# Context cross-attention of an eight-core perceiver kernel: latents repeated in their chunk, norm floors kept beside the key sums, loads reordered, and GpSimd's filter products spread differently

### What is the reference?

```python
ctx = layernorm(context) * gx + bx          # the mask removes padded rows
lat = layernorm(x) * gl + bl
q = rmsnorm(lat @ Wq.T, qn)                 # per head
k, v = split(concat([ctx @ Wkv.T, lat @ Wlkv.T], axis=1))
k = rmsnorm(k, kn)
out = softmax(8.0 * q @ k.T + mask) @ v @ Wo.T + bo
x = x + out
```

```python
K[d, l] = 2 * Re(sum_n dC[d, n] * exp(dtA[d, n] * l))    # 128 x 64 taps
p = top32_softmax(scores)                                # others are zero
ctx_text = mean_heads(p) @ v
x_mod = FiLM(x, ctx_text);  y = causal_conv(x_mod, K) + D_skip * x_mod
```

### What was edited?

The latents are copied by ACT into the second half of their chunk, so that the masking matmul and its row fall away. The floor of a key sum is written beside the sum (`sf`), so the maximum of the two becomes a reduction. The maximum over keys is kept and transposed in bf16, and its transpose and broadcast stand inside the key matmuls of the batch after next. SP's queue is reordered, DVE's filter denominator (`dve_den`) moves from layer 0 to layer 4, products 1 and 2 of the S4D filter stay ahead of layer 6, and products 3 and 4 move into layer 9. There the 1/z scaling of the fold matrix for the first tile moves from DVE to ACT.

```diff
@@ layer 0, buffers and loads
-    floor = [late.take(NCH + 1)[0:KP] for _ in range(3)]
+    sf = [late.take(4 * (NCH + 1)).rearrange("p (c h two) -> p c h two", h=2, two=2)[0:KP] for _ in range(3)]
-    mxp, mq = late.take(P)[0:KP], late.take(1)
+    mxp, mq = late.take(2 * P, BF16)[0:KP, 0:P], late.take(4, BF16)[:, 0:1]
         load_rows(e, 0)
+        e.wait_ge(setup["x_in"].sem, setup["x_in"](16))
         load_T(e, 0)
+        e.wait_ge(rows_in[0].sem, 16)
+        load_rows(e, 1)
         e.dma_start(g.w["l0x"][:, first:], g.a["l0x"][:, first:]).then_inc(f["l0_w_late"].sem, 16)
-        load_rows(e, 1)
         load_rows(e, 2)
+        e.wait_ge(f["l0_mask"].sem, f["l0_mask"](1))
+        load_mask(e, 0)
@@ in the loop of SP
+            if b >= 2 and b + RB - 2 < B:
+                e.wait_ge(f["o_mm"].sem, f["o_mm"](b - 1))
+                load_rows(e, b + RB - 2)
             if 1 <= b <= 3:
                 name = ("l0a", "l0f", "l1x")[b - 1]
                 e.dma_start(g.w[name], g.a[name]).then_inc(g.w_in[name].sem, 16)
-            if b >= 2 and b + RB - 2 < B:
-                e.wait_ge(f["o_mm"].sem, f["o_mm"](b - 1))
-                load_rows(e, b + RB - 2)
@@ POOL
-        p.memset(latT, 0.0).then_inc(f["l0_lat_zero"].sem, 1)
         own_context()
         key_fold(0)
+        own_low()
         scaled(0)
@@ DVE, key sums
-            v.tensor_tensor(ksum, ksum, floor[b % 3][:, :, None].to_broadcast([KP, NCH + 1, 2]), ALU.max)...
+            v.tensor_reduce(ksum, sf[b % 3], AX.X, ALU.max)...
@@ DVE, start: q_max now stands after row_stats(1) alone, row_variances(3) after key_max(0)
@@ DVE, layer 0
-                g.s4["dve_den"](e)
@@ ACT
+        a.activation(latT[:, :, S:], latT[:, :, 0:S], ACT.Copy).then_inc(f["l0_lat2"].sem, 1)
@@ PE, scores, maxima
-                    t.matmul(o, latT[:, b, :], wlat[:, b, :], start=True, stop=False)
-                    m = t.matmul(o, padrow, g.ones[0:1, :], start=False, stop=True)
+                    m = t.matmul(o, latT[:, b, :], wlat[:, b, :], start=True, stop=True)
-            t.transpose(misc[:, 0:KP], mxp, g.ident[0:KP, 0:KP])...
+            t.matmul(misc[:, 0:KP], mxp, g.ident_bf[0:KP, 0:KP], start=True, stop=True)...
-            max_T(b)
             if b + 2 < B:
-                keys(b + 2)
-            if b == B - 2:
-                values(0)
-            max_bcast(b)
+                keys(b + 2, {1: lambda: max_T(b), 3: lambda: max_bcast(b)})
+            else:
+                max_T(b)
+                if b == B - 2:
+                    values(0)
+                max_bcast(b)
@@ layers 4, 5 and 6
+        g.s4["dve_den"](e)                      # DVE, layer 4, behind its layer norm
-        g.s4["pool_products"](e, range(0, 5))
+        g.s4["pool_products"](e, range(0, 1))
+        if layer == 6:
+            e.wait_ge(ln1["ready"].sem, ln1["ready"](1))
+            g.s4["pool_products"](e, range(1, 3))
@@ layer 9, POOL
-        g.s4["pool_products"](e, range(5, 8))
+        g.s4["pool_products"](e, range(3, 8))
@@ layer 9, ACT (k == 0, ahead of its wait for the filter)
+                e.wait_ge(f["k_inv"].sem, f["k_inv"](1))
+                ln(s.activation(sel[0], g.fold, ACT.Copy, scale=zi[0]))
+                s.activation(unsel[0], sel[0], ACT.Copy, scale=-1.0).then_inc(f["k_sel_act"].sem, 1)
@@ layer 9, DVE (k == 1, r == 0)
-                    finish(0)                   # reciprocal and two scalings of g.fold
+                    inverse_sum(0).then_inc(f["k_inv"].sem, 1)
@@ layer 9, DVE, later: 1/H is applied once
-        v.tensor_copy(c1, g.ps[0:DC, 6, 0:S]).then_inc(f["k_c1_sb"].sem, 1)
+        v.tensor_scalar(c1, g.ps[0:DC, 6, 0:S], 1.0 / H, None, ALU.mult).then_inc(f["k_c1_sb"].sem, 1)
```

More of the change, by code:

```diff
@@ L230, in pool_late @@
         ln(p.memset(g.cT_hi[96:97, :], 1.0))
-        ln(p.tensor_copy(g.ident_bf, g.ident))
         ln(p.tensor_copy(g.tmask, g.t8))
@@ L355, in layer_l0_cross @@
     kinv = [late.take(2 * (NCH + 1)).rearrange("p (c h) -> p c h", h=2)[0:KP] for _ in range(2)]
-    mxp, mq = late.take(P)[0:KP], late.take(1)
+    mxp, mq = late.take(2 * P, BF16)[0:KP, 0:P], late.take(4, BF16)[:, 0:1]
+    late.take(1)
     mrow = late.take(P)[0:KP]
@@ L359, in layer_l0_cross @@
     zsel, zlat = late.take(S), late.take(CW)
-    padrow = late.take(KP)[0:1]
     maskf = tmp.take(KEYS)[0:B]
@@ L369, in layer_l0_cross @@
     first_norm = layernorm(g, g.x, lat, nt=NT, out_T=latT[:, :, 0:S], gain=g.col("l0x_gl"), shift=g.col("l0x_bl"), bank=4, again=True, between=lambda e: (row_stats(e, 0), row_variances(e, 0)))
-    f = flags(g, l0_own=1, l0_zero=1, l0_pool_w=1, l0_w_late=16, l0_lat_zero=1, l0_mask=1, l0_bo=1,
+    f = flags(g, l0_own=1, l0_zero=1, l0_pool_w=1, l0_w_late=16, l0_mask=1, l0_bo=1,
               c_var=B, c_std=B, c_stdT=B, c_stdT_sb=B, c_scaled=B, k_mm=NKS * B, k_sq=NKS * B, k_fold=B, k_sum=B, k_inv=B,
@@ L373, in layer_l0_cross @@
     f = steps(g, f, rows_T="l0_wT l0_latT", products="q_mm q_ss l0_F l0_F_lat l0_o0 l0_o1 l0_o2 l0_y1 l0_y2", dve_step="q_max q_ready l0_F_dve l0_norm0 l0_norm1 l0_norm2",
-              act_step="l0_wmean l0_wcentred l0_w_act q_sq l0_latr q_inv l0_F_act")
+              act_step="l0_wmean l0_wcentred l0_w_act q_sq l0_latr l0_lat2 q_inv l0_F_act")
     f.update(flags(g, x_done=1))
@@ L448, in sp @@
                 e.dma_start(g.w[name], g.a[name]).then_inc(g.w_in[name].sem, 16)
-            if b >= 2 and b + RB - 2 < B:
-                e.wait_ge(f["o_mm"].sem, f["o_mm"](b - 1))
-                load_rows(e, b + RB - 2)
     def pool(e):
         ln, p = g.link["pool"], nc.gpsimd
-        p.memset(latT, 0.0).then_inc(f["l0_lat_zero"].sem, 1)
-        e.wait_ge(f["l0_lat_zero"].sem, f["l0_lat_zero"](1))
-        ln = g.link["pool"]
         ln(p.memset(avT, 0.0))
@@ L464, in pool @@
         ln(p.memset(wall[DC:DC + 2, :, :], 1.0))
-        ln(p.memset(padrow, MASKED))
         for i in range(3):
-            ln(p.memset(floor[i][:, LAT:LAT + 1], 64.0e-16))
+            ln(p.memset(sf[i][:, LAT, :, 1], 64.0e-16))
         ln(p.memset(lnfloor, LN_FLOOR))
-        p.memset(padrow[:, 0:S], 0.0).then_inc(f["l0_zero"].sem, 1)
+        p.tensor_copy(g.ident_bf, g.ident).then_inc(f["l0_zero"].sem, 1)
         e.wait_ge(f["l0_zero"].sem, f["l0_zero"](1))
@@ L515, in own_context, with own_low @@
             ln(p.tensor_copy(g.cT_hi[0:DC, :], ctxT[0][0:DC, :]))
+        def own_low():
             p.tensor_tensor(g.cT_lo, ctxT[0][0:DC, :], g.cT_hi[0:DC, :], ALU.subtract).then_inc(f["l0_own"].sem, 1)
@@ L549, in key_sums @@
                 e.wait_ge(f["k_inv"].sem, f["k_inv"](b))
-            ln(v.tensor_reduce(ksum, ksq[b % 2].rearrange("p c (h d) -> p c h d", h=2)[:, :, :, 0:32], AX.X, ALU.add))
-            v.tensor_tensor(ksum, ksum, floor[b % 3][:, :, None].to_broadcast([KP, NCH + 1, 2]), ALU.max).then_inc(f["k_sum"].sem, 1)
+            ln(v.tensor_reduce(sf[b % 3][:, :, :, 0], ksq[b % 2].rearrange("p c (h d) -> p c h d", h=2)[:, :, :, 0:32], AX.X, ALU.add))
+            v.tensor_reduce(ksum, sf[b % 3], AX.X, ALU.max).then_inc(f["k_sum"].sem, 1)
             e.wait_ge(f["k_sum"].sem, f["k_sum"](b + 1))
@@ L555, in dve @@
         e.wait_ge(f["l0_zero"].sem, f["l0_zero"](1))
-        variances(1)
+        row_stats(e, 1)
         e.wait_ge(f["q_ss"].sem, f["q_ss"](1))
         v.tensor_scalar(qinv, g.ps[:, 3, :], 64.0e-16, None, ALU.max).then_inc(f["q_max"].sem, 1)
-        row_stats(e, 2)
+        row_variances(e, 1)
         e.wait_ge(f["q_inv"].sem, f["q_inv"](1))
         v.scalar_tensor_tensor(out=qn, in0=g.ps[:, 2, :], scalar=qfac, in1=qinv, op0=ALU.mult, op1=ALU.mult).then_inc(f["q_ready"].sem, 1)
-        row_variances(e, 2)
+        variances(2)
         e.wait_ge(f["l0_F"].sem, f["l0_F"](1))
@@ L568, in dve @@
         i.then_inc(f["l0_F_dve"].sem, 1)
+        key_sums(0)
         row_stats(e, 3)
-        key_sums(0)
-        row_variances(e, 3)
         def scores(b, j):
@@ L600, in dve @@
             key_max(b)
+            if b == 0:
+                row_variances(e, 3)
             if b + 1 < B:
@@ L663, in deviations @@
             ln(a.activation(lnv, mv.rearrange("p (c two) -> p c two", two=2)[:, :, 1], ACT.Ln, bias=g.eps5[0:KP, :]))
-            a.activation(floor[b % 3][:, 0:NCH], lnv, ACT.Exp, bias=lnfloor[0:KP, :])
+            a.activation(sf[b % 3][:, 0:NCH, :, 1], lnv[:, :, None].to_broadcast([KP, NCH, 2]), ACT.Exp, bias=lnfloor[0:KP, :])
             a.activation(std, lnv, ACT.Exp, scale=0.5)
@@ L709, in act @@
         deviations_T(0)
-        e.wait_ge(f["l0_mask"].sem, f["l0_mask"](1))
-        load_mask(e, 0)
         e.wait_ge(f["q_mm"].sem, f["q_mm"](1))
@@ L715, in act @@
         a.activation(latr[0:S, :, :], g.ps[0:S, 4:6, :].rearrange("p a (b d) -> p (a b) d", d=D), ACT.Copy).then_inc(f["l0_latr"].sem, 1)
-        deviations(1)
+        a.activation(latT[:, :, S:], latT[:, :, 0:S], ACT.Copy).then_inc(f["l0_lat2"].sem, 1)
```

(38 more changed lines are left out.)

### What did one profiled run look like?

One profiled execution on the slowest core, in us unless ns is written; L12 is line 12 of the kernel. 1 busy time (PEld: TensorE's weight loads), 2 busy tenths in 40 slices (PEclk: granted clock), 3 DMA queues, 4 the chain that ended last, 5 costly groups with the idle time before them and its releaser, 6 DMA issues.

```text
span 444.0 us, 7721 instructions; the slowest of 8 cores (439.7 to 444.0 us)
## 1 busy us (share of the span) xinstructions
PE 391.5 (88%) x2910; PEld 276.3 (62%) x2930; DVE 292.2 (66%) x733; ACT 192.9 (43%) x397; POOL 222.5 (50%) x248
## 2 busy tenths in 40 slices
PE   2898999999889897999999998989998836898887
PEld 1577999898745543578886464678874313674444
DVE  2988998889868865565634524756346499936463
ACT  3544454442438744275561443465643341114531
POOL 6955978778590030044446999954332169302000
PEclk9999999999999996999999999999999977999999
DMA  6747866000000000989300000000004000460000
GB/s 154 221 119 226 247 190 224 3 3 1 0 1 0 0 2 0 326 289 321 142 1 3 0 1 1 0 1 1 1 0 156 0 0 1 139 241 0 1 2 3
DMA packets 5798, 33.59 MB, mean 76 GB/s; under 512 B 1233, under 2 KB 2050, under 8 KB 4994
## 3 DMA queue, kind: packets, MB, share of 16 engines
q1 hardware_dynamic: 4992, 32.97, 23.2%
q10 hardware_dynamic: 770, 0.13, 0.2%
HBM read 32.96 MB, written 0.03 MB: 74 GB/s over the span
## 4 chain that ended last, share of the span: by engine, by line
PE 52%; DVE 28%; ACT 8%; DMA 4%; issue 4%; POOL 1%; SPq 1%; ACTq 0%; DVEq 0%; POOLq 0%
PE banks L245 6%; DMA room<-in_ctx_rows 4%; DVE room L2613 3%; PE banks L800 3%; PE banks L865 3%; DVE room L2608 3%; PE banks L1611 3%; PE banks L1627 2%; PE banks L1631 2%; PE banks L1628 2%; PE banks L839 2%; PE banks L1612 2%; PE banks L1613 2%; PE banks L1590 2%; PE banks L1902 2%
## 5 line engine op out<-in xcount | busy, mean ns | idle before, releaser
L245 PE MATMUL banks<-ctx_hi 128*128 128x512 bf16 x390 | 101.7, 392 | 13.0 <-DVE room L2613 11.0
L1429 POOL TENSOR_TENSOR room<-room 128x768 bf16<-128x768 f32 (+1 forms) x24 | 40.6, 1693 | 65.9 <-ACT room L1468 39.9
L245 PEld LDWEIGHTS banks<-ctx_hi 128*128 128x128 bf16 x410 | 39.8, 104 | 51.2 <-issue 15.6
L1491 DVE TENSOR_REDUCE room<-banks 128x1 f32<-128x512 f32 x64 | 34.8, 584 | 20.7 <-PE banks L1590 20.1
L1467 ACT ACTIVATE room<-banks 128x768 bf16<-128x768 f32 (+1 forms) x32 | 27.7, 865 | 29.4 <-PE banks L1613 25.8
L506 POOL TENSOR_TENSOR room<-room 128x1792 f32<-128x1792 f32 x7 | 23.5, 3358 | 14.5 <-ACT room L696 14.5
L1611 PE MATMUL banks<-room,ctxT_hi 97*128 97x256 bf16 x104 | 28.5, 274 | 0.0
L1612 PE MATMUL banks<-room,ctxT_hi 96*128 96x256 bf16 x104 | 28.4, 273 | 0.0
L1613 PE MATMUL banks<-room,ctxT_lo 96*128 96x256 bf16 x104 | 28.1, 270 | 0.0
L1468 ACT ACTIVATE room<-banks 128x768 f32<-128x768 f32 (+1 forms) x32 | 27.5, 860 | 0.0
L589 DVE TENSOR_REDUCE room<-room 128x128 f32<-128x1792 f32 x8 | 26.6, 3328 | 0.3
(11 more groups left out here) (583 smaller groups left out, 904.7 us busy)
## 6 DMA issues: line engine op xcount, KB each, us to landing
room<-in_moe SPq DMA_DIRECT2D x1, 6144.0 KB, 31.5
room<-in_ctx_rows SPq DMA_DIRECT2D x9, 637.0 KB, 6.8
room<-in_ctx_T SPq DMA_DIRECT2D x8, 624.0 KB, 6.5
room<-in_moe SPq DMA_DIRECT2D x1, 4100.0 KB, 15.8
room<-in_l1s SPq DMA_DIRECT2D x1, 2048.0 KB, 9.8
room<-in_l1x SPq DMA_DIRECT2D x1, 1920.0 KB, 12.2
room<-in_l2x SPq DMA_DIRECT2D x1, 1920.0 KB, 35.5
room<-in_moe_b SPq DMA_DIRECT2D x1, 1024.0 KB, 6.8
```

What stands on the lines that cost most here:

```text
L245: g.nc.tensor.matmul(g.ps[:, bank, :], rows[:, 0:P], rows[:, 0:BANK], start=True, stop=True)
L1429: eng.tensor_tensor(pl[k % 3][:, 0:n, :], pf[k % 2][:, 0:n, :], ph[k % 3][:, 0:n, :], ALU.subtract).then_inc(sem, 1)
L1491: v.tensor_reduce(pm[:, u // 4, u % 4:u % 4 + 1], unit_bank(b, u)[:, 0:n], AX.X, ALU.max).then_inc(f["x_red"].sem, 1)
```

### How long did it take before?

| what | value |
|---|---|
| time, median of 3 (lowest to highest) | 447.0 us (445.55 to 490.66) |
| profiled execution | 446.02 us |
| span of its slowest core (all cores) | 444.0 us (439.7 to 444.0) |
| busy PE / DVE / POOL / ACT | 391.5 / 292.2 / 222.5 / 192.9 us |
| chain that ended last | PE 52%, DVE 28%, ACT 8%, DMA 4%, issue 4% |

### What happened to the run time?

Change in run time: +0.5%.

The changed kernel takes 448.1 us (median) against 447.0 us. The ratio is 1.005, with an interval of 1.0027 to 1.0073; it is taken over the fast executions alone, in which no die of the chip runs at a lowered clock. Forecast were 440.0 us and a faster kernel; the time lies outside the range of 435.5 to 445.0 us.

The account below looks back on a forecast made before the run. Layer 0's loop was taken as paced by DVE in its first half and PE in its second. Layer 0, layer 6 and layer 9 gave 8 + 2 - 2.7 = about 7 us off: 440.0 us, range 435.5 to 445.0 us.

Parts of the forecast that it names:

- The late filter, +2.7 us: Layer 9: POOL's filter ready near 389.9 instead of 381.9 us, ACT's second-tile exponential ends late for DVE, costing about 2.7 us.
- the microsecond spared on DVE: Layer 9: DVE is spared a microsecond there, which the late filter's cost swallows.
- The slower side: PE waits for DVE's maximum, 1 us in each of eight batches, and the late filter costs 5 us: about 449 us.
- Layer 0, -8 us: Layer 0 as a whole comes out about 8 us shorter.
- The second half, paced by PE: Layer 0: no masking matmuls, bf16 transpose and broadcast of the maximum; 0.7 us in about three and a half batches, 2.5 us.
- The floor as a reduction: Layer 0's DVE half: the floor's tensor_tensor falls from 1.11 to about 0.2 us, 0.9 us in four batches, 3.5 us.
- The wait for batch 7's rows: Layer 0: batch 7's statistics waited 1.55 us for rows queued behind layer 3's weights; that wait should go.
- The start: Layer 0: the reordered start gives perhaps 1 us.
- Layer 6, -2 us: Ahead of layer 6: two POOL products fewer no longer hold up first low halves and a layer norm step, about 2 us.

### Why was the prediction wrong?

**The main cause.** The forecast took 8 us away in layer 0 and 2 us in layer 6, and added 2.7 us in layer 9. Layer 9 lost 9.0 us instead, and layer 0 gained less. Two of POOL's filter products were moved into it, so ACT, which waits for the filter ahead of the second tile's exponential, got it late. DVE then waited 3.83 us and PE stood idle 3.85 us, behind a fill of 26 matmuls sized for the old schedule; PE's clock fell to half for the next 13.7 us, over 20 selection matmuls that took 4.43 us instead of 2.45 and nearly all that followed up to DVE's work with the filter. With 18 more filling matmuls in the gap the kernel took 442.7 instead of 448.1 us, which is inside the range of the forecast, and the stretch in layer 9 took 47.2 instead of 53.4 us. With ACT's wait put behind both exponentials instead, and nothing else altered in the changed kernel, it took 438.9 us.

**The late filter, +2.7 us: right in mechanism and size.** The forecast was that the second exponential would end 2.7 us after DVE wants it, and that the microsecond spared on DVE would be swallowed. DVE came 1.0 us earlier and waited 3.83. With the clock held up, the stretch was 47.2 us against 44.4 before, 2.8 us more. The products moved alone, in the old kernel, cost 2.7 us on the two cores whose clock stayed up.

**What the sum left out, +6.2 us.** The step that failed is the one that put layer 9's cost at the delay alone: a wait was priced as its length, and PE's state behind it was not asked about. The profile of before had the warning: its fill ended at 391.0 us, and the matmuls that it protects began at 391.04. Any later start meant idle PE.

**The slower side.** The strongest way to a slower kernel was said to be PE waiting for DVE's maximum in every batch, with 5 us from the late filter. The first did not happen: on the slowest core PE sat idle before none of the eight transposes, and in the late batches transpose and broadcast cost 0.06 us each on the chain. The second was too small.

**Layer 0, -8 us: too much.** Averaged over the eight cores, its last add came 5.5 us earlier (124.4 to 118.9 us); between the slowest cores of the two profiles it was 2.6 us. Its parts, on core 4 of both traces unless said otherwise, by the starts of the maximum over keys, which come once a batch:

- The second half, paced by PE: 2.5 us forecast, 2.55 us measured over the last three intervals (2.4 on average over the cores). The size is right in part by luck: 0.3 to 0.4 us of it goes with the filter's denominator, which left this part of the layer and was not in the term; with it back, the three intervals took 27.0 instead of 26.6 us (27.3 instead of 27.0 on average).
- The floor as a reduction: 3.5 us forecast, 0.9 us in each of four batches; measured about 1.9 us. The first three intervals became 1.0 us shorter in all, and the fourth gained 0.9 us from the floor. The tensor_tensor took 1.1 us in only three of the first five batches and 0.19 us in the other two, and the stall was multiplied by all; of the three, the first gave back only 0.35 us, as DVE waits for others just ahead of that step, 1.31 us before and 0.86 after. The reduction itself is as forecast, 0.21 us every time. Each time that the tensor_tensor took 1.1 us, a folding step of POOL ran beside it and ended with it. The Trainium skill's "SBUF — State Buffer", section "Who interferes with whom", says that a tensor_tensor with both inputs in SBUF contends with GpSimd's reads, and a tensor_reduce never does on trn2; the 0.19 to 1.13 us of the one and the 0.21 us of the other agree.
- The wait for batch 7's rows: 1.55 us forecast, about 0.7 us measured. The fourth interval, which holds it, is 1.57 us shorter, but 0.9 us of that is the floor, and 0.85 us of the wait for DMA was left. The wait also differed by core, which one core's row did not show: before, it was 0.4 to 2.1 us on five cores and none on three, 0.8 us on average; after, 0.25 us on average.
- The start: 1 us forecast. On average 0.4 us came back, but the latest first maximum of the eight cores went from 32.8 to 35.2 us, on core 7, and this core set the time. There PE idled 1.92 us for the row of deviations, and its clock was 0.50 for 6.8 us from 19.3 us on. What share the new order of loads has in that stays open. With SP's first loads in the old order and ACT's wait last the kernel took 437.5 us, against 438.9 us with the wait last alone, and the ratios' intervals overlap; the first maximum spread from 31.1 to 33.4 us over the cores instead of 30.1 to 35.0, but four of the eight still had the lower clock for about 3 us, which no core had before the change.

**Layer 6, -2 us: right.** It gave 2.2 us. POOL's first low halves (the bf16 remainders of the probabilities) no longer waited behind five products: they started 12.8 instead of 15.5 us behind the layer norm ahead of layer 6, and that layer norm step took 0.53 instead of 1.12 us. But with the rest of the change as it was, the gain cost more than it gave. With the products back the kernel took 445.6 us, since POOL's filter began 3.6 us later than it used to, waiting for the denominator that the change moved into layer 4; with the denominator back too it took 441.3 us. The forecast took the denominator's move for free, and had layer 6's delay down to the number of products only. The move pays with ACT's wait put last: 438.9 us.

The remaining 1.1 us between layer 0 and layer 6 is no gain of the change: this stretch differs by core (144.7 to 146.9 us before, 144.9 to 147.4 after), and averaged over the eight cores it took 145.8 us before and 146.2 after.

### What carries over to other kernels?

Ask of each delay on the way to a PE burst how long PE is then idle: a fill of fixed length is part of the schedule, and has to grow with the delay it covers. Here 2.8 us of lateness cost 9.0. Before a producer is made later, look at the order in which its consumer's engine waits; moving one wait behind work that doesn't need it was worth 9.2 us of the time. And when a contention stall is to be removed, count in how many of the instructions it occurs, not how large it is in the worst.

### What did the runs show of the hardware that was not expected?

- PE's idle time alone did not decide the clock. With the products moved alone, PE idled 2.35 us on core 3 and 2.37 us on core 2 at the same place of the same execution, and only core 3's clock fell, 6.2 us for it. In this kernel a gap of this size is a risk that differs by core, and since the slowest core counts, it was paid in all four executions (450.9 to 452.3 us).
- At the start of the changed kernel 1.92 us of idle PE on core 7 was followed by the lower clock, and 2.53 us at the same place on core 4 was not; 16 key matmuls took 3.67 us on the one and 2.02 us on the other. First core 7, then core 4:

```profile
19.23 3.67 PE L803 MATMUL banks<-room 97*128 97x128 f32 x16 [1.92 <-DMA room<-room]
```

```profile
20.19 2.02 PE L803 MATMUL banks<-room 97*128 97x128 f32 x16 [2.53 <-DMA room<-room]
```

- Useless matmuls can buy time: 18 more of them, 3.9 us of work, made the kernel 5.4 us faster.
